# Order of the transposes in the expert stage: the second four logit transposes move between the first-half dispatch transposes, and the combine exponentials move one step later on ScalarE

## The chip, the cores and the metric

The kernel runs on one core of one Trainium2 chip. The metric is device time in microseconds (us) of one execution. Three runs of the kernel before gave 2463.66, 2465.01 and 2466.85 us; their median is 2465.01. The profiled execution took 2465.73 us, of which 2463.8 us lie between its first and its last instruction (the span).

Five engines work side by side, each through its own list of instructions, in order: TensorE (PE in the profile, its weight loads PEld), VectorE (DVE), ScalarE (ACT), GpSimd (POOL) and SyncE (SP), which starts transfers. They are joined by semaphores alone. An instruction whose semaphore has not come up holds everything behind it on its engine.

## The reference, cut to what matters

Three stages follow each other, for 8 batches of 544 rows (512 tokens from `x`, 32 text rows) of 192 features. The change lies in the third, a soft mixture of 4 experts with 256 slots each (1024 columns in all):

```python
logits = einsum('bnd,esd->bnes', x, phi)           # x: layer-normed rows
dispatch = softmax(logits, axis=1)                 # over the rows n
combine = softmax(logits.reshape(B, N, E * S), axis=-1)   # over the 1024 columns
slots = einsum('bnd,bnes->besd', x, dispatch)
h = gelu(einsum('besd,edh->besh', slots, w1) + b1)
y = einsum('besh,ehd->besd', h, w2) + b2
out = einsum('besd,bnes->bnd', y, combine)
```

Ahead of it stand a Fourier tokenizer and an attention of 12 heads, each with its own code, which the change does not touch. All arithmetic is float32; a product in float32 is made from high and low parts (`..h`, `..l`) in a faster format.

## The kernel before, in words

The expert stage is `ffn_phase`. It loops over 8 batches (`Fori(0, NB)`), and each engine walks in each batch through the same list of units that `ffn_order` returns (L996). The list is written out by hand; there is no planner. For every unit each engine has its own branch: TensorE makes the product or the transposes of the unit into one of 4 PSUM slots, and ScalarE and VectorE read the slot. Unit number k in the list uses slot k mod 4, so TensorE may begin unit k only when the last reader of unit k-4 is done (`slot_free`, L1128, with the readers in `released`, L1106).

The units that the change and the prediction speak of, in the order of their work. Rows come in five tiles t (four of 128 rows, one of 32), the 1024 columns in eight tiles m of 128, and in two halves a.

- `("L", t, a)`: logits of row tile t, column half a. VectorE takes the maximum of the slot (`ff_nmh`, L1275), ScalarE then copies the slot to `logit` (L1212).
- `("LT", m)`: TensorE transposes column tile m of `logit` (5 transposes, L1391; all logits of that half must be copied out first). VectorE takes the maximum over the 544 rows (`ff_nmd`, L1296); ScalarE waits for it and writes the exponential to `disp` with its sum (L1216, an ACTIVATE and a short read of the accumulator). Then the reciprocal of the sum is taken on VectorE (L1097) and the tile is scaled by it (L1103), tiles 0, 4 and 5 on GpSimd, the others on VectorE. On VectorE these last steps hang behind chosen units (the table `done`, L1315): tile 4 behind `("LT", 5)`, tile 5 behind `("LT", 6)`, tiles 6 and 7 behind `("LT", 7)`.
- `("DT", t, a)`: TensorE transposes half a of the scaled dispatch weights back for row tile t (4 transposes, L1406). ScalarE copies the slot to its high part (L1227; for the tile of 32 rows two copies, L1226 and L1227), and VectorE, once that copy is there, subtracts it from the slot for the low part (L1291).
- combine exponentials (L1242 to L1246): five exponentials over 1024 columns each on ScalarE, from `logit`, which belong to no unit of their own. In the kernel before they stand behind the branch of `("LT", 7)`.
- `("SL", d, a)`: the product of the rows with the dispatch weights of half a, for feature part d (13 matmuls of 512 columns, L1354). It waits for the low part of all five row tiles of `("DT", t, a)` (L1411) and for its slot. VectorE (a = 0) or ScalarE (a = 1) rounds the slot, VectorE takes the rest.
- `("CT", m)`: transposes of the combine weights, copied out by VectorE.
- `("H", e, part)`, `("Y", e)`, `("O", t)`, `("TR", m)`: the experts' two products, the output and the transposes for the next batch.

The first-half dispatch transposes and the second four logit transposes do not depend on each other: the first use column tiles 0 to 3, the second 4 to 7.

Of the kernel before, what the change touches and what calls it, by code (L numbers as in the profile page):

```python
# [28 lines left out]
NTILE = len(TQ)  # L29
# [16 lines left out]
NM = ES // P  # L46
# [391 lines left out]
def take_wait(eng, taken):  # L438

    eng.sem_inc(taken, 1)  # L440
# [555 lines left out]
def ffn_order():  # L996

    order = [("L", t, 0) for t in range(NTILE)]
    order += [("L", 0, 1), ("LT", 0), ("LT", 1), ("LT", 2), ("L", 1, 1), ("LT", 3), ("L", 2, 1), ("L", 3, 1), ("L", 4, 1)]
    order += [("DT", t, 0) for t in range(NTILE)]
    order += [("LT", 4), ("LT", 5), ("LT", 6), ("LT", 7), ("SL", 0, 0), ("SL", 1, 0)]
    order += [("DT", t, 1) for t in range(NTILE)]
    order += [("CT", 0), ("CT", 1), ("CT", 2), ("SL", 0, 1), ("CT", 3), ("CT", 4), ("SL", 1, 1)]
    order += [("CT", 5), ("CT", 6), ("CT", 7)]
    for e in range(NE):
        order += [("H", e, 0), ("H", e, 1)] + ([("Y", e - 1)] if e else [])  # L1010
    return order + [("TR", 0), ("TR", 1), ("Y", NE - 1)] + [("O", t) for t in range(NTILE)]


def ffn_phase(nc, sem, h, lead, aps):


    b1_d, w2_d, b2_d, out_d = aps
    shared_rows = lead.rows
    order = ffn_order()
    NU = len(order)  # L1020
    at = {u: i for i, u in enumerate(order)}
# [3 lines left out]
    with ExitStack() as ctx:  # L1025
# [86 lines left out]
        def slot(u):  # L1112
            return slots[at[u] % 4]

        def dispatch(t, a):


            if t == NTILE - 1:
                return dt_low[0:NT, t, :]
            return dt0[0:TQ[t], t, :] if a == 0 else dt1[0:TQ[t], t, HS:ES]  # L1120

        def full_wait(eng, it, u):
            if ahead(it):
                eng.wait_ge(pro_full, u[1] + 1)
            else:
                full.wait(eng, it, at[u] + 1)
# [23 lines left out]
        @block.sync  # L1150
        def _(sp):
            sp.dma_start(b1[:, :], b1_d).then_inc(b_in, 16)
            sp.dma_start(b2[:, :, :].rearrange("p e d -> p (e d)"), b2_d[:, 0:(NE - 1) * D]).then_inc(b_in, 16)
            sp.dma_start(b2_last[:, :], b2_d[:, (NE - 1) * D:]).then_inc(b_in, 16)
            sp.dma_start(w2[:, :, :, :].rearrange("p e m d -> p (e m d)"), w2_d).then_inc(w2_in, 16)
            sent.start(sp)
            with sp.Fori(0, NB) as b:
                main = out_d[bass.ds(b, 1), 0:NX, :].rearrange("o (t p) d -> p (o t) d", p=P)
                tail = out_d[bass.ds(b, 1), NX:N, :].rearrange("o n d -> (o n) d")
                rows = h[:, bass.ds(b * NTILE, NTILE - 1), :]  # L1160
                last = rows_of(h, b, NTILE - 1)
                fin_ok.wait(sp, b, NTILE)
                take_wait(sp, taken)
                sp.dma_start(main, rows).then_inc(sent.sem, 16)
                sp.dma_start(tail, last).then_inc(sent.sem, 16)

            sp.wait_ge(sent.sem, (NB + 1) * 32)
# [14 lines left out]
        @block.scalar  # L1182
        def _(act):
            for s in (hn_high, logit_out, comb_ok, disp_exp, dt_out, sl_h, hid_ok):
                s.start(act)
            tr_h.start(act, 2)
            def high(b, u):
                full_wait(act, b, u)
                act.activation((x1h if u[1] else x0h)[:, :], slot(u)[:, 0:N], ACT.Copy).then_inc(tr_h.sem, 1)

            high(-1, ("TR", 0))
            high(-1, ("TR", 1))

            act.wait_ge(const_ok, 4)
            act.wait_ge(b_in, 48)
            with act.Fori(0, NB) as b:
                for u in order:
                    kind = u[0]
                    if kind == "TR":
                        high(b, u)  # L1200
                    elif kind == "L":
                        t, tq = u[1], TQ[u[1]]
                        cs = slice(u[2] * HS, (u[2] + 1) * HS)

                        if u[2] == 0:

                            full.wait(act, b, at[u] + 1)
                            if t == NTILE - 1:
                                act.activation(hn_h[2 * NT:3 * NT, t, :], hn[0:NT, t, :], ACT.Copy)
                            act.activation(hn_h[0:tq, t, :], hn[0:tq, t, :], ACT.Copy).then_inc(hn_high.sem, 1)  # L1210
                        half_max.wait(act, b, nth[u])
                        act.activation(logit[0:tq, t, cs], slot(u)[0:tq, 0:HS], ACT.Copy).then_inc(logit_out.sem, 1)  # L1212
                    elif kind == "LT":
                        m = u[1]
                        maxd.wait(act, b, m + 1)
                        act.activation(disp[:, m, :], slot(u)[:, 0:N], ACT.Exp, bias=nmd[:, m:m + 1],  # L1216
                                       accum_out=sumd[:, m:m + 1]).then_inc(disp_exp.sem, 1)
                    elif kind == "DT":
                        t, a = u[1:]
                        if a == 1 and t < NTILE - 1:  # L1220

                            comb_ok.wait(act, b, t + 1)
                            take_wait(act, taken)
                        full.wait(act, b, at[u] + 1)
                        if t == NTILE - 1:
                            act.activation(dt_low[NT:2 * NT, t, :], slot(u)[0:NT, 0:HS], ACT.Copy)  # L1226
                        act.activation(dispatch(t, a), slot(u)[0:TQ[t], 0:HS],  # L1227
                                       ACT.Copy).then_inc(dt_out.sem, 1)
                    elif kind == "SL" and u[2] == 1:
                        cs = slice(u[2] * HS, (u[2] + 1) * HS)  # L1230
                        full.wait(act, b, at[u] + 1)
                        act.activation((s1h if u[1] else s0h)[:, cs], slot(u)[:, 0:HS], ACT.Copy).then_inc(sl_h.sem, 1)
                    elif kind == "H":
                        e, part = u[1:]
                        full.wait(act, b, at[u] + 1)
                        ms = range(4) if part == 0 else range(4, FM)
                        for m in ms:
                            last = act.activation(hid[:, e % 2, m, :], slot(u)[:, (m - ms[0]) * NS:(m - ms[0] + 1) * NS],  # L1238
                                                  ACT.Gelu_apprx_tanh, bias=b1[:, e * FM + m:e * FM + m + 1])
                        last.then_inc(hid_ok.sem, 1)  # L1240

                    for i in (range(NTILE) if u == ("LT", NM - 1) else ()):  # L1242
                        tq = TQ[i]
                        maxc.wait(act, b, 1)
                        act.activation(comb[0:tq, i, :], logit[0:tq, i, :], ACT.Exp, bias=nmc[0:tq, i:i + 1],  # L1245
                                       accum_out=sumc[0:tq, i:i + 1]).then_inc(comb_ok.sem, 1)  # L1246
# [267 lines left out]
```

## Time and profile before

| What | Value |
|---|---|
| median of 3 runs | 2465.01 us |
| profiled execution | 2465.73 us |
| its span | 2463.8 us |
| PE busy | 2333.4 us, 95% |
| DVE busy | 1758.8 us, 71% |
| ACT busy | 1438.6 us, 58% |
| POOL busy | 296.2 us, 12% |
| mean granted TensorE clock | 0.993 of full |
| DMA, mean over the span | 46 GB/s |

A busy time is the time in which an engine has an instruction of the program in work; its share is taken over all three stages, which have different limits. The expert stage fills the last 710 us of the span: from its first logit product at 1754.93 us to the end. Windows below are in us from the span's start. The batch from 2108.50 us on is the one that is read closely; the others have the same shape.

### The profile page before, as it was taken

The numbers are of one execution on the slowest core, as the hardware profiler recorded it, in microseconds if no ns is written. First come the engines' busy times: TensorE is split into PE (matmuls) and PEld (weight loads), VectorE is DVE, ScalarE is ACT, GpSimd is POOL, SyncE is SP. The second block draws the span as 40 slices with busy tenths as digits, with TensorE's granted clock in tenths as the row PEclk, the third lists the DMA queues.
The fourth block names the chain that finished last, engine by engine and source line by source line (L and its number), as shares of the span: only waits on it lengthen the run. The fifth ranks groups of instructions, "written<-read, shape, count | busy, mean of one in ns | idle before, by whom it ended". The sixth has DMA issues, their size and how long they took to land. (4 is left out here: it accounts for less than half of the span.)

```text
span 2463.8 us, 44044 instructions
## 1 busy us (share of the span) xinstructions
PE 2333.4 (95%) x15802; PEld 2191.1 (89%) x15802; DVE 1758.8 (71%) x3187; ACT 1438.6 (58%) x2958; POOL 296.2 (12%) x410
## 2 busy tenths in 40 slices
PE   8899999998999999999999999999899999999999
PEld 8899999997898989989898998988697798789788
DVE  9999888895787877787787778778636535644643
ACT  4344344452787777777777777777635435434542
POOL 3400000011011111111111111111201001000100
PEclk9899999998999999999999999999999999999999
DMA  6300000001322323222222322234100000000000
GB/s 220 111 21 17 21 17 17 21 24 43 71 53 66 71 48 71 51 67 57 64 68 48 70 57 61 57 71 137 72 6 2 7 7 0 7 7 0 7 7 7
DMA packets 70206, 112.56 MB, mean 46 GB/s; under 512 B 24896, under 2 KB 29632, under 8 KB 68672
## 3 DMA queue, kind: packets, MB, share of 16 engines
q1 hardware_dynamic: 67136, 100.40, 15.9%
q0 software_dynamic: 2944, 10.49, 1.4%
q8 instruction: 78, 1.28, 0.2%
q14 instruction: 48, 0.39, 0.1%
HBM read 32.78 MB, written 9.63 MB: 17 GB/s over the span
## 5 line engine op out<-in xcount | busy, mean ns | idle before, releaser
L358 PE MATMUL tok_acc<-tok_w,tok_feat 128*128 128x192 f32 x3456 | 570.5, 329 | 20.7 <-ACT tok_feat L295 10.0
L358 PEld LDWEIGHTS tok_acc<-tok_w,tok_feat 128*128 128x128 f32 x3456 | 568.1, 192 | 22.6 <-issue 10.2
L752 ACT ACTIVATE at_pt_h<-at_bank 128x512 fp32r<-128x512 f32 (+2 forms) x576 | 303.8, 542 | 105.2 <-PE at_bank L952 66.6
L829 DVE TENSOR_REDUCE at_negmax<-at_slot 128x1 f32<-128x544 f32 (+1 forms) x432 | 308.7, 717 | 67.1 <-PE at_slot L931 52.6
L836 DVE TENSOR_TENSOR at_pt_l<-at_bank,at_pt_h 128x512 fp32r<-128x512 f32 (+1 forms) x432 | 281.1, 655 | 79.1 <-ACT at_pt_h L752 75.4
L952 PE MATMUL at_bank<-ident,at_prob 128*128 128x128 f32 (+1 forms) x1920 | 289.1, 274 | 28.1 <-DVE at_pt_h L836 18.0
L745 ACT ACTIVATE at_prob<-at_slot,at_negmax 128x544 f32<-128x544 f32 x384 | 272.4, 710 | 44.7 <-DVE at_negmax L829 41.3
L709 POOL TENSOR_TENSOR h<-at_scaled,h 128x192 f32<-128x192 f32 (+1 forms) x288 | 162.8, 593 | 942.4 <-issue 942.4
L964 PE MATMUL at_o<-at_pt_h,at_v_s 128*128 128x272 f32 x960 | 264.5, 309 | 0.0
L952 PEld LDWEIGHTS at_bank<-ident,at_prob 128*128 128x128 f32 (+1 forms) x1920 | 210.4, 131 | 57.2 <-issue 47.7
L930 PE MATMUL at_slot<-at_k_s,at_q_s 128*128 128x272 f32 x768 | 228.0, 316 | 30.4 <-ACT at_prob L745 16.8
L295 ACT ACTIVATE tok_feat<-tok_turn 128x1024 f32<-128x1024 f32 x96 | 101.6, 1058 | 239.1 <-PE tok_acc L358 183.7
L931 PE MATMUL at_slot<-at_k_z,at_q_s 128*128 128x272 f32 x768 | 207.1, 288 | 0.0
L257 DVE SCALAR_TENSOR_TENSOR tok_turn<-tok_x,tok_freq,tok_whole 128x512 f32<-128x512 f32 x240 | 181.0, 795 | 36.4 <-ACT tok_feat L298 16.6
L967 PE MATMUL at_o<-at_pt_l,at_v_s 128*128 128x272 f32 x768 | 204.3, 288 | 0.0
L930 PEld LDWEIGHTS at_slot<-at_k_s,at_q_s 128*128 128x128 f32 x768 | 145.0, 189 | 41.8 <-ACT at_prob L745 25.1
L964 PEld LDWEIGHTS at_o<-at_pt_h,at_v_s 128*128 128x128 f32 x960 | 174.4, 188 | 4.0 <-DVE at_pt_h L836 1.3
L984 PE MATMUL at_slot<-at_wo,at_o_s 128*128 128x192 f32 x768 | 142.6, 329 | 6.4 <-ACT at_o_s L756 6.4
L931 PEld LDWEIGHTS at_slot<-at_k_z,at_q_s 128*128 128x128 f32 x768 | 145.4, 189 | 0.0
L967 PEld LDWEIGHTS at_o<-at_pt_l,at_v_s 128*128 128x128 f32 x768 | 145.1, 189 | 0.0
L1238 ACT ACTIVATE ff_hid<-ff_slot,ff_b 128x256 f32<-128x256 f32 x192 | 73.6, 482 | 110.0 <-PE ff_slot L1354 110.0
L984 PEld LDWEIGHTS at_slot<-at_wo,at_o_s 128*128 128x128 f32 x768 | 122.7, 190 | 10.5 <-issue 8.0
(193 smaller groups left out, 4574.7 us busy)
## 6 DMA issues: line engine op xcount, KB each, us to landing
at_k_s<-at_qk_h SPq DMA_DIRECT2D x192, 136.0 KB, 2.4
at_q_s<-at_qk_h SPq DMA_DIRECT2D x96, 136.0 KB, 2.4
at_q_s<-at_q_l SPq DMA_DIRECT2D x96, 136.0 KB, 2.4
at_k_z<-at_k_l SPq DMA_DIRECT2D x96, 136.0 KB, 2.4
tok_x<-in_x_dram SPq DMA_DIRECT2D x40, 256.0 KB, 2.6
tok_w<-in_w_tok_dram SPq DMA_DIRECT2D x4, 1152.0 KB, 10.4
out_dram<-h SPq DMA_DIRECT2D x8, 384.0 KB, 2.7
at_stage<-in_w_qkv_dram SPq DMA_DIRECT2D x2, 1152.0 KB, 13.9
```

The lines of the kernel that those rows point to most:

```text
L257: dve.scalar_tensor_tensor(turn[:, s, jj, :], x[:, c, :], freq[:, j:j + 1], whole[:, jj, :], ALU.mult, ALU.subtract).then_inc(turn_ok.sem, 1)
L358: last = pe.matmul(acc[t][:, 0:D], feat[:, s, kind, jj, t * P:(t + 1) * P], w[:, k, :], start=(k == 0), stop=(k == NKU - 1))
L745: act.activation(dst.rearrange("p (a n) -> p a n", a=2), slot_view(b, step, tq, HALF), ACT.Exp, bias=negmax[0:tq, n, i:i + 1], accum_out=r ...
L752: last = act.activation(dst, src, ACT.Copy)
L829: dve.tensor_reduce(negmax[0:tq, n, i:i + 1], slot_view(b, step, tq, HALF), AXXY, ALU.max, negate=True).then_inc(max_ok.sem, 1)
L836: last = dve.tensor_tensor(dst, src, high.bitcast(F32), ALU.subtract)
L930: pe.matmul(slot[0:tq, a, 0:HALF], q_s[:, par, e, q], k_s[:, par, e, k], start=True, stop=False)
L931: last = pe.matmul(slot[0:tq, a, 0:HALF], q_s[:, par, e, q], k_z[:, par, e, k], start=False, stop=True)
L952: last = pe.transpose(bank[0:kw, t * P:(t + 1) * P], prob[:, n % 2, t, (i - 1) * P:(i - 1) * P + kw], ident[:, :])
L964: last = pe.matmul(o_ps[:, a, 0:HALF], v_s[:, t, n, :], pt_h[:, t, q], start=(t == 0), stop=(t == NTILE - 1))
L967: last = pe.matmul(o_ps[:, a, 0:HALF], v_s[:, t, n, :], pt_l[:, t, q], start=False, stop=False)
L984: last = pe.matmul(dst, o_s[:, rows], wo[:, n, :], start=True, stop=True)
```

## The change

Two edits, in the list and in one condition. In `ffn_order` the five units `("DT", t, 0)` and the four units `("LT", 4)` to `("LT", 7)` stood one group behind the other; now they alternate, and `("DT", 4, 0)` closes the row. On ScalarE the five combine exponentials hung on `("LT", 7)`; now they hang on `("DT", 4, 0)`, which again is the last unit ahead of `("SL", 0, 0)`. As the list is one for all engines, TensorE, VectorE and ScalarE all change their order, and with it the slots that the nine units use. No instruction of work is added or removed.

```diff
     order = [("L", t, 0) for t in range(NTILE)]
     order += [("L", 0, 1), ("LT", 0), ("LT", 1), ("LT", 2), ("L", 1, 1), ("LT", 3), ("L", 2, 1), ("L", 3, 1), ("L", 4, 1)]
-    order += [("DT", t, 0) for t in range(NTILE)]
-    order += [("LT", 4), ("LT", 5), ("LT", 6), ("LT", 7), ("SL", 0, 0), ("SL", 1, 0)]
+    order += [u for t in range(4) for u in (("DT", t, 0), ("LT", 4 + t))]
+    order += [("DT", 4, 0), ("SL", 0, 0), ("SL", 1, 0)]
     order += [("DT", t, 1) for t in range(NTILE)]
...
-                    for i in (range(NTILE) if u == ("LT", NM - 1) else ()):
+                    for i in (range(NTILE) if u == ("DT", NTILE - 1, 0) else ()):
                         tq = TQ[i]
                         maxc.wait(act, b, 1)
                         act.activation(comb[0:tq, i, :], logit[0:tq, i, :], ACT.Exp, bias=nmc[0:tq, i:i + 1],
```

ScalarE in the kernel before, from the first dispatch copy of a batch to the combine exponentials. L1227 and L1226 are the copies of the high part, L1216 the exponentials of the logit transposes, L1245 those of the combine weights; rows that only set registers are left out.

```order
L1227 ACTIVATE ff_dt0<-ff_slot2 128x512 [waits ff_full]
L1227 ACTIVATE ff_dt0<-ff_slot3 128x512 [waits ff_full]
L1227 ACTIVATE ff_dt0<-ff_slot0 128x512 [waits ff_full]
L1227 ACTIVATE ff_dt0<-ff_slot1 128x512 [waits ff_full]
L1226 ACTIVATE ff_rows_or_low<-ff_slot2 32x512 [waits ff_full]
L1227 ACTIVATE ff_rows_or_low<-ff_slot2 32x512
L1216 ACTIVATE ff_disp,ff_sumd<-ff_slot3,ff_nmd 128x544 [waits ff_maxd]
L1216 ACTIVATE ff_disp,ff_sumd<-ff_slot0,ff_nmd 128x544 [waits ff_maxd]
L1216 ACTIVATE ff_disp,ff_sumd<-ff_slot1,ff_nmd 128x544 [waits ff_maxd]
L1216 ACTIVATE ff_disp,ff_sumd<-ff_slot2,ff_nmd 128x544 [waits ff_maxd]
L1245 ACTIVATE ff_comb,ff_sumc<-ff_logit,ff_nmc 128x1024 [waits ff_maxc] x4
```

The same place on ScalarE with the change:

```order
L1227 ACTIVATE ff_dt0<-ff_slot2 128x512 [waits ff_full]
L1216 ACTIVATE ff_disp,ff_sumd<-ff_slot3,ff_nmd 128x544 [waits ff_maxd]
L1227 ACTIVATE ff_dt0<-ff_slot0 128x512 [waits ff_full]
L1216 ACTIVATE ff_disp,ff_sumd<-ff_slot1,ff_nmd 128x544 [waits ff_maxd]
L1227 ACTIVATE ff_dt0<-ff_slot2 128x512 [waits ff_full]
L1216 ACTIVATE ff_disp,ff_sumd<-ff_slot3,ff_nmd 128x544 [waits ff_maxd]
L1227 ACTIVATE ff_dt0<-ff_slot0 128x512 [waits ff_full]
L1216 ACTIVATE ff_disp,ff_sumd<-ff_slot1,ff_nmd 128x544 [waits ff_maxd]
L1226 ACTIVATE ff_rows_or_low<-ff_slot2 32x512 [waits ff_full]
L1227 ACTIVATE ff_rows_or_low<-ff_slot2 32x512
L1245 ACTIVATE ff_comb,ff_sumc<-ff_logit,ff_nmc 128x1024 [waits ff_maxc] x4
```

The four exponentials moved up, each one behind a copy; three of the copies and the pair for the small tile now stand behind an exponential that waits for VectorE's maximum (`ff_maxd`).

VectorE in the kernel before, from the first low part of the half on. L1291 is the low part of a dispatch tile, which waits for ScalarE's copy (`ff_dt_out`); L1296 is the maximum of a logit transpose, L1097 the reciprocal.

```order
L1291 TENSOR_TENSOR ff_rows_or_low<-ff_slot2,ff_dt0 128x512 [waits ff_dt_out]
L1291 TENSOR_TENSOR ff_rows_or_low<-ff_slot3,ff_dt0 128x512 [waits ff_dt_out]
L1291 TENSOR_TENSOR ff_rows_or_low<-ff_slot0,ff_dt0 128x512 [waits ff_dt_out]
L1291 TENSOR_TENSOR ff_rows_or_low<-ff_slot1,ff_dt0 128x512 [waits ff_dt_out]
L1291 TENSOR_TENSOR ff_rows_or_low<-ff_slot2,ff_rows_or_low 32x512 [waits ff_dt_out]
L1296 TENSOR_REDUCE ff_nmd<-ff_slot3 128x1 [waits ff_full]
L1296 TENSOR_REDUCE ff_nmd<-ff_slot0 128x1 [waits ff_full]
L1097 RECIPROCAL ff_rd<-ff_sumd 128x1 [waits ff_disp_exp]
L1296 TENSOR_REDUCE ff_nmd<-ff_slot1 128x1 [waits ff_full]
```

The same place on VectorE with the change:

```order
L1291 TENSOR_TENSOR ff_rows_or_low<-ff_slot2,ff_dt0 128x512 [waits ff_dt_out]
L1296 TENSOR_REDUCE ff_nmd<-ff_slot3 128x1 [waits ff_full]
L1291 TENSOR_TENSOR ff_rows_or_low<-ff_slot0,ff_dt0 128x512 [waits ff_dt_out]
L1296 TENSOR_REDUCE ff_nmd<-ff_slot1 128x1 [waits ff_full]
L1097 RECIPROCAL ff_rd<-ff_sumd 128x1 [waits ff_disp_exp]
L1291 TENSOR_TENSOR ff_rows_or_low<-ff_slot2,ff_dt0 128x512 [waits ff_dt_out]
L1296 TENSOR_REDUCE ff_nmd<-ff_slot3 128x1 [waits ff_full]
L1097 RECIPROCAL ff_rd<-ff_sumd 128x1 [waits ff_disp_exp]
L1291 TENSOR_TENSOR ff_rows_or_low<-ff_slot0,ff_dt0 128x512 [waits ff_dt_out]
L1296 TENSOR_REDUCE ff_nmd<-ff_slot1 128x1 [waits ff_full]
```

The maxima moved between the low parts; from the second pair on, each maximum stands behind a low part that waits for ScalarE. The low part of the small tile, the last of the half, now comes behind the scaling of tiles 6 and 7.

## Rows read from the trace of the kernel before

**Rows 1.** The chain that ended last, in order of time: start us, us, what.
```profile
1754.93 7.19 PE ff_slot L1354 x20
...
2108.50 4.84 PE ff_slot L1354 x20
...
2196.30 4.84 PE ff_slot L1354 x20
```

**Rows 2.** Busy time by stretch of one batch: stretch, length, engines' busy us, PEclk.
```profile
2123.61:2131.19 7.58, 5.54 (x40) 4.12 (x41) 5.98 (x12) 5.45 (x11) 0.00 (x0) 1.00 0.00 0
2143.18:2196.30 53.12, 53.12 (x358) 50.58 (x358) 16.07 (x45) 14.14 (x30) 1.43 (x2) 1.00 0.00 0
```

**Rows 3.** Timeline of TensorE: start us, us, instruction, [idle before <-releaser].
```profile
2129.51 0.74 PE L1391 MATMUL ff_slot<-ident,ff_logit 128*128 128x128 f32 x5 [0.30 <-DVE ff_rows_or_low L1291]
2131.19 0.47 PE L1354 MATMUL ff_slot<-ff_dt,ff_hn_h 128*128 128x512 f32 x1 [0.95 <-ACT ff_disp L1216]
...
2137.30 1.47 PE L1406 MATMUL ff_slot<-ident,ff_disp 128*128 128x128 f32 x12
2139.21 0.63 PE L1406 MATMUL ff_slot<-ident,ff_disp 128*128 128x128 f32 x4 [0.44 <-DVE ff_s1l L1312]
2140.35 0.60 PE L1406 MATMUL ff_slot<-ident,ff_disp 128*32 128x128 f32 x4 [0.51 <-DVE ff_rows_or_low L1291]
...
2143.18 0.47 PE L1354 MATMUL ff_slot<-ff_dt,ff_hn_h 128*128 128x512 f32 x1 [0.30 <-DVE ff_rows_or_low L1291]
```

**Rows 4.** Timeline of ScalarE, same batch.
```profile
2121.36 0.71 ACT L1216 ACTIVATE ff_disp<-ff_slot,ff_nmd 128x544 f32<-128x544 f32 x1 [0.82 <-DVE ff_nmd L1296]
...
2122.06 0.59 ACT L1212 ACTIVATE ff_logit<-ff_slot 128x512 f32<-128x512 f32 x1
...
2125.08 2.01 ACT L1227 ACTIVATE ff_dt<-ff_slot 128x512 fp32r<-128x512 f32 x4
2127.31 0.59 ACT L1226 ACTIVATE ff_rows_or_low<-ff_slot 32x512 fp32r<-32x512 f32 x1 [0.22 <-PE ff_slot L1406]
2127.91 0.59 ACT L1227 ACTIVATE ff_rows_or_low<-ff_slot 32x512 fp32r<-32x512 f32 x1
2130.00 0.71 ACT L1216 ACTIVATE ff_disp<-ff_slot,ff_nmd 128x544 f32<-128x544 f32 x1 [1.51 <-DVE ff_nmd L1296]
...
2133.10 1.14 ACT L1245 ACTIVATE ff_comb<-ff_logit,ff_nmc 128x1024 f32<-128x1024 f32 x1
...
2138.76 2.00 ACT L1227 ACTIVATE ff_dt<-ff_slot 128x512 fp32r<-128x512 f32 x4
```

**Rows 5.** Timeline of VectorE, same batch.
```profile
2125.69 2.48 DVE L1291 TENSOR_TENSOR ff_rows_or_low<-ff_slot,ff_dt 128x512 fp32r<-128x512 f32 x4 [0.93 <-ACT ff_dt L1227]
2128.53 0.68 DVE L1291 TENSOR_TENSOR ff_rows_or_low<-ff_slot,ff_rows_or_low 32x512 fp32r<-32x512 f32 x1 [0.36 <-ACT ff_rows_or_low L1227]
...
2138.22 0.69 DVE L1312 TENSOR_TENSOR ff_s1l<-ff_slot,ff_s1h 128x512 fp32r<-128x512 f32 x1
2139.37 2.48 DVE L1291 TENSOR_TENSOR ff_rows_or_low<-ff_slot,ff_dt 128x512 fp32r<-128x512 f32 x4 [0.45 <-ACT ff_dt L1227]
```

**Rows 6.** L1296 in the whole run: duration ns min/median/max, first and last start.
```profile
L1296 DVE TENSOR_REDUCE ff_nmd<-ff_slot x64: 709/716/727, 1765.7 to 2395.0; 128x1 f32<-128x544 f32 x64
```

**Rows 7.** Stretches at the lower clock, columns as in rows 2.
```profile
84.43:87.40 2.97, 2.97 (x9) 2.97 (x10) 2.81 (x4) 1.06 (x1) 0.43 (x1) 0.50 0.57 174
95.90:101.05 5.15, 5.15 (x16) 5.15 (x17) 4.84 (x8) 2.82 (x5) 1.04 (x2) 0.50 0.45 154
606.94:613.05 6.11, 6.11 (x20) 6.11 (x21) 0.58 (x2) 0.87 (x2) 0.00 (x0) 0.50 0.00 0
```

**Rows 8.** TensorE's timeline at the start of those stretches.
```profile
84.43 4.31 PE L358 MATMUL tok_acc<-tok_w,tok_feat 128*128 128x192 f32 x16 [3.55 <-ACT tok_feat L302]
95.90 1.33 PE L358 MATMUL tok_acc<-tok_w,tok_feat 128*128 128x192 f32 x3 [7.16 <-ACT h L311]
...
606.94 0.56 PE L930 MATMUL at_slot<-at_k_s,at_q_s 128*128 128x272 f32 x1 [10.93 <-DMA at_k_z<-at_k_l]
```

## The prediction

> **What bounds the kernel now.** I read the chain that ended last first, since it shows whose time counts. In the expert stage it repeats from batch to batch: the logit products start at 2108.50 and again at 2196.30, so a batch takes 87.80 us [rows 1], and there are 8 batches. What lengthens or shortens one batch counts eight times.
>
> Next I split a batch into stretches by busy time, to see where TensorE sets the pace. From 2143.18 to the next batch it is busy 53.12 of 53.12 us; from 2123.61 to 2131.19, the place of the change, only 5.54 of 7.58 us [rows 2]. So the change acts in a stretch in which TensorE waits for ScalarE and VectorE, and a delay made there is not caught up later, since the tail is filled by TensorE alone. A gain is bounded by the 2.04 us of waiting.
>
> Last come the timelines of the three engines. In the kernel before they work in bulk: ScalarE makes four dispatch copies in a row from 2125.08, 2.01 us in all [rows 4]; VectorE follows with four low parts in 2.48 us, then the fifth [rows 5]; then come the maxima, and the exponentials from 2130.00. The slot product (the reader should look for the first L1354 with `ff_dt`) starts at 2131.19, 0.95 us late, when the exponential of column tile 4 frees its slot [rows 3].
>
> **The change, part by part.** Nothing is added or removed; the cost is in what waits behind what.
>
> *The pairs.* ScalarE's list is now copy 0, exponential 4, copy 1, exponential 5, and so on; VectorE's is low part 0, maximum 4, low part 1, maximum 5. An exponential waits for its maximum; the maximum stands behind a low part; the low part waits for its copy; the copy stands behind the previous exponential. That closes a ring: the two engines no longer overlap but take turns. One round, from copy to copy:
>
> - copy started to low part started: 0.61 (2125.08 in rows 4 to 2125.69 in rows 5);
> - low part started to the next VectorE instruction started: 0.60 (four take 2.48, one 0.68, so (2.48 - 0.68) / 3) [rows 5];
> - the maximum: 0.72 [rows 6];
> - handing over: 0.03 (a copy from 2127.91 for 0.59 in rows 4, its low part at 2128.53 in rows 5);
> - exponential started to the next ScalarE instruction started, the accumulator read included: 0.70 (2121.36 to 2122.06) [rows 4].
>
> Sum 2.66 us. The first copy still starts at 2125.08, because everything ahead of it stands as before. Four rounds put the pair of copies of the small tile at 2125.08 + 10.64 = 2135.72. Its second copy follows 0.60 later (2127.31 to 2127.91) [rows 4], the low part 0.62 after that (2127.91 to 2128.53) [rows 4, 5], taking 0.68, and TensorE starts 0.30 after its end [rows 3]: 2135.72 + 0.60 + 0.62 + 0.68 + 0.30 = 2137.92. The slot product needs all five low parts, so it starts there and not at 2131.19: 6.73 us later.
>
> *What I cost at nothing here.* TensorE's transposes lie beside the ring. The tightest is that of column tile 4: the last logit copy ends about where the first dispatch copy begins, at 2125.1 [rows 4], so with 0.30 of start and 0.74 of transposing [rows 3] it is there at about 2126.2, and VectorE asks for it at 2125.69 + 0.60 = 2126.29. Were it late, each 0.1 us would cost 0.1 us a batch. The slots are free in time: the last logit transpose waits for the exponential of tile 5, done at about 2130.5, and is asked for at 2134.3. The scalings of tiles 6 and 7 on VectorE, now ahead of the last low part, fall into its wait for the pair of copies (1.9 us after the last maximum). GpSimd's two scalings start earlier and are done earlier. No DMA moves.
>
> *Given back.* In the kernel before ScalarE's combine exponentials, 2133.10 to 2138.76, hold the second-half copies, which start at 2138.76 although TensorE began to transpose for them at 2137.30 [rows 3, 4]. Now they run from about 2136.8 to 2142.5, under the two slot products (6.11 us, 2131.19 to 2137.30), which end at 2144.03. So they hold nothing any more. What is late next is VectorE: its low part of the second slot product moves from 2138.22 to 2144.95, and the first low part of the second half can follow 0.60 later, at 2145.55, against 2139.37 before [rows 5]: 6.18 later. The transposes of the small tile (2140.35) and the next slot product (2143.18) wait for this row of low parts [rows 3] and move by the same 6.18. From there on TensorE is full, so a batch grows by 6.18 us, and eight by 49.4 us.
>
> *The clock.* TensorE's last transposes of the half wait for low part 2 (2125.69 + 2 x 2.66 + 0.69) and end at about 2132.6. Then TensorE is idle until 2137.92, some 5.3 us, and in the 5 us ahead it has only four groups of transposes of 0.6 to 0.74 us. In this trace idle times of 3.55, 7.16 and 10.93 us [rows 8] were each followed by a stretch at a granted clock of 0.50, that is 1.2 GHz in place of 2.4 [rows 7]; the waits of the expert stage, up to 0.95 us [rows 3], left it at 1.00 [rows 2]. The slot products then lie on the path and run at half speed for a while, so half of the stretch is lost: 2.97 / 2 = 1.49, 5.15 / 2 = 2.58, 6.11 / 2 = 3.06 [rows 7]; the first logit products of the stage, which also start after a wait, take 7.19 instead of 4.84, a loss of 2.35 [rows 1]. The trace does not show a gap of 5.3 us. Its price lies between nothing (the clock holds) and 3.06; 5.3 is midway between 3.55 and 7.16, so I take midway between their prices, 2.0 us. Eight times 2.0 is 16.0 us.
>
> The Trainium skill, page "TensorE: Matmul & The Clock Gate", section "What's actually happening", says it from the other side: "the default state is throttled, and activity releases the throttle". By that rule a long wait of TensorE's is paid twice, once as a wait and once in the slow products behind it; without it the sum would end at the 49.4 us. The trace agrees where TensorE waited 3.55 us or longer, and no row of it has a gap like the new one between steady products.
>
> *Sum.* On the profiled execution's own 2465.73 us: 49.4 + 16.0 = 65.4, so 2531.1 us. The median of the runs is 0.7 below that execution, so I predict 2530.4 us, 2.7% slower.
>
> **The rivals.**
>
> 1. The ring is there, but the clock holds. For it: the scattered transposes may count as activity. Against: rows 7 and 8. Time: 2465.0 + 49.4 = 2514.4 us.
> 2. It gets faster: exponential 4 starts at 2125.08 + 0.61 + 0.60 + 0.72 + 0.03 = 2127.04 and not at 2130.00, so the slot that the first slot product waits for is free three microseconds earlier, and the combine exponentials leave the path of the second half. For it: that exponential is what ended the longest wait, 0.95 us [rows 3]. All of the 2.04 us of waiting gone would be 8 x 2.04 = 16.3, so 2448.7 us. It decides if the fifth low part is done by about 2130.9 as well; the ring puts its end at 2137.6, since it stands behind four rounds. Only if the copies did not stand behind the exponentials could it hold.
> 3. The delay is mostly hidden, because the second half waited for ScalarE anyway. Then only the move of the combine exponentials counts, 2133.10 to 2136.8: 8 x 3.7 = 29.6, so 2494.6 us. Against: the slot products end at 2144.03, behind the exponentials' end at 2142.5, and TensorE has them all to do.
> 4. The alternation evens out and nothing moves, 2465 us. Against: all three lists do change, and bulk work of two engines that overlapped is cut into turns.
>
> **How the numbers follow.** Forecast (ring and clock) 0.76; clock holds 0.17; mostly hidden 0.04; faster 0.02; no change 0.01. A measurement of this kernel can tell about 0.2%, 5 us, from no change: slower 0.97, same 0.01, faster 0.02. The forecast alone reaches from 2514.4 + 8 x 1.49 = 2526.3 to 2514.4 + 8 x 3.06 = 2538.9. A tenth of a microsecond in each round's sum is 8 x 4 x 0.1 = 3 us, which I add at both ends, and the range takes in rival 1: 2511 to 2542 us.
>
> **What would show it.** ScalarE's exponentials L1216 of tiles 5 to 7 and copies L1227 should alternate 2.66 us apart, each exponential after an idle time of about 1.4 us put down to VectorE's maximum L1296; VectorE's low parts should wait about 1.3 us for the copy. The first slot product should wait some 5 us for the low part of the small tile, no longer for the exponential. The combine exponentials should lie under the slot products, and the second half should move by 0.5 us less than the first slot product did. The batch should take 94.0 us at full clock, about 96 with the granted clock at 0.50 at the start of the slot products. The forecast is wrong if exponentials and copies of different pairs overlap, or if the granted clock stays at 1.00 through the slot products.

## The result, and the profile after

The changed kernel takes 2528.38 us (median of 4 runs, 2527.17 to 2529.57) against 2465.05 us for the kernel before in the same comparison: a ratio of 1.0255, 95% interval 1.0241 to 1.027. The forecast was 2530.4 us, in a range of 2511 to 2542. The profiled execution of the change took 2527.49 us, 61.8 us more than that of the kernel before.

The chain that ended last, changed kernel, in order of time (start us, us, what):

```profile
2139.12 4.84 PE ff_slot L1354 x20
2168.57 7.79 PE ff_slot L1354 x26
...
2234.71 4.84 PE ff_slot L1354 x20
```

A batch now lasts 2234.71 - 2139.12 = 95.59 us, where rows 1 have 87.80: 7.79 us more, and eight times that is 62.3 us. The whole difference is in this stage. The batch from 2139.12 answers to the one from 2108.50 before; 30.62 us lie between their clocks.

ScalarE's timeline in that batch (the numbers in brackets are the idle time before and who ended it), in answer to [rows 4]:

```profile
2155.69 0.57 ACT L1227 ACTIVATE ff_dt<-ff_slot 128x512 fp32r<-128x512 f32 x1
2157.65 0.71 ACT L1216 ACTIVATE ff_disp<-ff_slot,ff_nmd 128x544 f32<-128x544 f32 x1 [1.39 <-DVE ff_nmd L1296]
...
2158.35 0.59 ACT L1227 ACTIVATE ff_dt<-ff_slot 128x512 fp32r<-128x512 f32 x1
2160.33 0.71 ACT L1216 ACTIVATE ff_disp<-ff_slot,ff_nmd 128x544 f32<-128x544 f32 x1 [1.39 <-DVE ff_nmd L1296]
...
2161.03 0.59 ACT L1227 ACTIVATE ff_dt<-ff_slot 128x512 fp32r<-128x512 f32 x1
2163.01 0.71 ACT L1216 ACTIVATE ff_disp<-ff_slot,ff_nmd 128x544 f32<-128x544 f32 x1 [1.39 <-DVE ff_nmd L1296]
```

VectorE's timeline of the same stretch, in answer to [rows 5]:

```profile
2156.29 0.69 DVE L1291 TENSOR_TENSOR ff_rows_or_low<-ff_slot,ff_dt 128x512 fp32r<-128x512 f32 x1 [0.93 <-ACT ff_dt L1227]
2156.90 0.71 DVE L1296 TENSOR_REDUCE ff_nmd<-ff_slot 128x1 f32<-128x544 f32 x1
2158.97 0.69 DVE L1291 TENSOR_TENSOR ff_rows_or_low<-ff_slot,ff_dt 128x512 fp32r<-128x512 f32 x1 [1.36 <-ACT ff_dt L1227]
2159.58 0.71 DVE L1296 TENSOR_REDUCE ff_nmd<-ff_slot 128x1 f32<-128x544 f32 x1
...
2167.74 0.68 DVE L1291 TENSOR_TENSOR ff_rows_or_low<-ff_slot,ff_rows_or_low 32x512 fp32r<-32x512 f32 x1 [0.40 <-ACT ff_rows_or_low L1227]
```

Read the two fences together, by time: copy 2155.69, low part 2156.29, maximum 2156.90, exponential 2157.65, next copy 2158.35. Each instruction releases the next or stands directly ahead of it on its engine, the copies are 2.66 and 2.68 us apart, and in every round ScalarE is idle for 1.39 us and, from the second round on, VectorE for about 1.3. Before, the copies were half a microsecond apart (four in 2.01 us).

TensorE's timeline, from the last transposes of the first half on, in answer to [rows 3]:

```profile
2162.68 1.01 PE L1406 MATMUL ff_slot<-ident,ff_disp 128*32 128x128 f32 x4
2168.57 0.77 PE L1354 MATMUL ff_slot<-ff_dt,ff_hn_h 128*128 128x512 f32 x1 [4.87 <-DVE ff_rows_or_low L1291]
...
2176.18 1.47 PE L1406 MATMUL ff_slot<-ident,ff_disp 128*128 128x128 f32 x12
2178.09 1.19 PE L1406 MATMUL ff_slot<-ident,ff_disp 128*128 128x128 f32 x8 [0.44 <-DVE ff_s1l L1312]
2179.28 1.96 PE L1397 MATMUL ff_slot<-ident,ff_comb 128*128 128x128 f32 x15
2181.57 0.47 PE L1354 MATMUL ff_slot<-ff_dt,ff_hn_h 128*128 128x512 f32 x1 [0.33 <-DVE ff_rows_or_low L1291]
```

The first slot product starts 29.45 us into the batch; before it was 22.69. What it waits for has changed: the low part of the small tile, for 4.87 us, in place of the exponential, for 0.95. The stretches around it (length, busy us of PE, PEld, DVE, ACT, POOL, then the granted TensorE clock), in answer to [rows 2]:

```profile
2154.24:2168.57 14.33, 6.32 (x41) 4.54 (x41) 8.43 (x18) 8.37 (x17) 3.29 (x2) 0.76 0.00 0
2168.57:2171.80 3.23, 3.23 (x8) 2.55 (x9) 0.00 (x0) 3.23 (x7) 0.00 (x0) 0.50 0.00 0
...
2181.57:2234.71 53.14, 53.14 (x358) 50.58 (x358) 16.05 (x45) 14.14 (x30) 1.43 (x2) 1.00 0.00 0
```

TensorE is busy for 6.32 us in the stretch of the change, where it was 5.54 before, but spread over 14.33 us and not 7.58. The first 3.23 us of the slot products run at 1.2 GHz. The tail of the batch is untouched: 53.14 us, full.

### The profile page after: what moved, and what is told of

Its sections match the earlier page's. It is cut to its first block and busy times, and to the rows that moved or that the text cites. A ratio compares the mean times of both kernels' runs of the same rounds, so it can differ in the third digit from the quotient of the medians.

```text
span 2525.6 us, 44044 instructions
## 1 busy us (share of the span) xinstructions
PE 2348.2 (93%) x15802; PEld 2200.0 (87%) x15802; DVE 1753.2 (69%) x3187; ACT 1442.9 (57%) x2958; POOL 295.8 (12%) x410
```

## The experiments

The profiles of these kernels are read in batches from the middle of the stage, and places are given as us from the batch's first logit product, so that they can be set beside each other: the first slot product stands at 22.69 before and at 29.45 with the change. Ratios are to the kernel before, run beside them.

**The ring cut on ScalarE.** The changed kernel, in which ScalarE alone walks a list with three pairs exchanged. The lines of the expert stage have numbers higher by 4 in this kernel.

```diff
+            act_order = list(order)
+            for t in range(3):
+                i = act_order.index(("LT", 4 + t))
+                act_order[i:i + 2] = [act_order[i + 1], act_order[i]]
             with act.Fori(0, NB) as b:
-                for u in order:
+                for u in act_order:
```

> The changed kernel, with one edit on ScalarE alone: copy 1, 2 and 3 of the first half stand one place earlier, ahead of the exponential that each stood behind (copy 0, copy 1, exponential 4, copy 2, exponential 5, copy 3, exponential 6, exponential 7, copies of the small tile). TensorE, VectorE and the slots stay as in the change. Theory (a ring of copy, low part, maximum and exponential makes ScalarE and VectorE take turns): the ring is cut, pairs overlap, the first slot product starts about 2134.4 on the clock of the batch read closely (before 2131.2, change 2138.0), a batch is 2.7 us longer than before, so 2465 + 21.6 = 2487 us with the clock at 1.00, up to 2500 if the remaining idle time of some 3.4 us still lowers it. Rival (TensorE's order and the slots make the delay): nothing changes on TensorE, so 2528 us as with the change.

Measured: 2500.15 us, ratio 1.0139 (1.0122 to 1.0156). VectorE's timeline (batch from 2034.20):

```profile
2051.36 0.69 DVE L1295 TENSOR_TENSOR ff_rows_or_low<-ff_slot,ff_dt 128x512 fp32r<-128x512 f32 x1 [0.93 <-ACT ff_dt L1231]
2051.97 0.71 DVE L1300 TENSOR_REDUCE ff_nmd<-ff_slot 128x1 f32<-128x544 f32 x1
2052.84 0.69 DVE L1295 TENSOR_TENSOR ff_rows_or_low<-ff_slot,ff_dt 128x512 fp32r<-128x512 f32 x1 [0.15 <-ACT ff_dt L1231]
2053.45 0.71 DVE L1300 TENSOR_REDUCE ff_nmd<-ff_slot 128x1 f32<-128x544 f32 x1
2054.15 0.67 DVE L1295 TENSOR_TENSOR ff_rows_or_low<-ff_slot,ff_dt 128x512 fp32r<-128x512 f32 x1
```

VectorE's list is that of the change, word for word, and its waits of 1.3 us are gone. The low parts are 1.3 to 1.5 us apart and not 2.68. The first slot product starts at 25.69 (2059.89), 3.0 us later than before, where 3.2 was expected. TensorE's order and the slots are those of the change, so the rival falls in its strong form: 3.76 of the 6.76 us go with ScalarE's list alone. The 3.0 us that stay lie with VectorE's list and TensorE's, which this run does not part; the one place where TensorE still holds ScalarE, 0.88 us ahead of the second copy, leaves 0.15 us of waiting on VectorE. This batch lasts 91.88 us, 4.08 more than before, of which 1.55 are slower slot products (7.84 us on the chain, 6.29 at full clock). The pair takes 7.84 to 8.58 us in all eight batches, so of the remaining 34 us some 20 belong to the order and some 14 to the clock.

**The first edit alone.** The changed kernel, with the old condition.

```diff
-                    for i in (range(NTILE) if u == ("DT", NTILE - 1, 0) else ()):
+                    for i in (range(NTILE) if u == ("LT", NM - 1) else ()):
```

> The first edit alone: the alternation, with the combine exponentials left behind the unit of the last logit transpose, ahead of the copies of the small tile. Theory: the five exponentials (5.66 us) now come between the fourth round and the last copies, so the first slot product starts 5.66 us later than with the change; a batch is 6.18 + 5.66 = 11.84 us longer than before plus 1.5 to 3 us for the clock: 2572 to 2584 us. Rival (the loss of the change comes from the move of the combine exponentials, and the alternation is neutral): about 2465 us.

Measured: 2582.39 us, ratio 1.0471 (1.0454 to 1.0489). ScalarE's and TensorE's timelines (batch from 2065.51):

```profile
2092.07 0.72 ACT L1216 ACTIVATE ff_disp<-ff_slot,ff_nmd 128x544 f32<-128x544 f32 x1 [1.39 <-DVE ff_nmd L1296]
2092.78 1.14 ACT L1245 ACTIVATE ff_comb<-ff_logit,ff_nmc 128x1024 f32<-128x1024 f32 x1
...
2098.55 0.59 ACT L1226 ACTIVATE ff_rows_or_low<-ff_slot 32x512 fp32r<-32x512 f32 x1
...
2100.59 0.77 PE L1354 MATMUL ff_slot<-ff_dt,ff_hn_h 128*128 128x512 f32 x1 [10.73 <-DVE ff_rows_or_low L1291]
```

The five exponentials stand between the fourth round and the last copies, and the first slot product starts at 35.08, 5.63 us behind that of the change. So the alternation is the costlier edit, and next to it the second edit saves 54 us.

**The second edit alone.** The kernel before, with the condition of the change.

```diff
-                    for i in (range(NTILE) if u == ("LT", NM - 1) else ()):
+                    for i in (range(NTILE) if u == ("DT", NTILE - 1, 0) else ()):
```

> The second edit alone: the old order of the units, with the combine exponentials moved behind the last dispatch copy of the first half, now ahead of the exponentials of the second four logit transposes. Theory: the move costs by itself, since the exponential of tile 4, which frees the slot of the first slot product, starts at about 2134.1 instead of 2130.0; the slot product starts 4.05 us later, 0.55 is given back in the second half as the combine exponentials no longer hold the copies there, and TensorE is idle for 5 us, so the clock falls for about 1.6 us a batch: 2465 + 8 x (3.5 + 1.6) = 2506 us, 2493 if the clock holds. Rival (the loss is the alternation's alone): 2465 us.

Measured: 2510.18 us, ratio 1.0177 (1.016 to 1.0194). ScalarE's and TensorE's timelines (batch from 2038.01):

```profile
2057.90 1.13 ACT L1245 ACTIVATE ff_comb<-ff_logit,ff_nmc 128x1024 f32<-128x1024 f32 x1
...
2063.55 0.69 ACT L1216 ACTIVATE ff_disp<-ff_slot,ff_nmd 128x544 f32<-128x544 f32 x1
...
2064.72 0.76 PE L1354 MATMUL ff_slot<-ff_dt,ff_hn_h 128*128 128x512 f32 x1 [4.98 <-ACT ff_disp L1216]
```

The first slot product starts at 26.71, 4.0 us later than before. In the old order the move puts 5.66 us of exponentials ahead of the one that frees the slot, so it has a price there, and its worth depends on the order around it.

**TensorE kept busy.** The changed kernel with 27 products a batch that nothing reads (L1451 in its profile).

```diff
                     last.then_inc(full.sem, 1)
+                    fill = {("DT", 2, 0): 2, ("LT", 6): 2, ("DT", 3, 0): 3, ("LT", 7): 2, ("DT", 4, 0): 18}
+                    for _ in range(fill.get(u, 0)):
+                        pe.matmul(slot(("DT", 4, 0))[:, 512:1024], phi0h[:, 0:P], phi0h[:, 0:512], start=True, stop=True)
```

> The changed kernel with 27 products a batch added on TensorE that nothing reads (128x512 of constant operands into a half of a PSUM slot that is free then), placed where TensorE waits in the rounds (9) and after the last transposes of the half (18, about 4.2 us of the 4.9 us of idle time ahead of the first slot product). Theory (1.6 us a batch is the granted clock at 0.50 after TensorE's long wait): the clock stays at 1.00, the slot products take 6.1 us instead of 7.7, the start of the first one stays where it is, and the time is 2528 - 8 x 1.6 = 2515.5 us. Rival (the slot products are long for another reason, or the fill gets in the way): 2528 us or more.

Measured: 2516.44 us, ratio 1.0204 (1.0187 to 1.0221): more work, and some 12 us less time than the change. Stretches of the batch from 2040.18, columns as above:

```profile
2050.00:2069.64 19.64, 16.57 (x91) 12.05 (x90) 13.03 (x29) 11.86 (x27) 5.24 (x3) 1.00 0.00 0
2069.64:2075.75 6.11, 6.11 (x26) 4.93 (x27) 1.38 (x2) 4.80 (x10) 0.00 (x0) 1.00 0.00 0
```

The first slot product still starts at 29.46, as in the change, but the granted clock stays at 1.00 and the two slot products take 6.11 us, where the change has 7.61 (2168.57 to 2176.18). So 1.5 us a batch are the clock's, and the rest of the loss, some 50 us (2516.44 against 2465.97 for the kernel before beside it), is the order's.

**Two rounds in place of four.** The kernel before, with this list.

```diff
-    order += [("DT", t, 0) for t in range(NTILE)]
-    order += [("LT", 4), ("LT", 5), ("LT", 6), ("LT", 7), ("SL", 0, 0), ("SL", 1, 0)]
+    order += [("DT", 0, 0), ("LT", 4), ("DT", 1, 0), ("LT", 5), ("DT", 2, 0), ("DT", 3, 0), ("DT", 4, 0)]
+    order += [("LT", 6), ("LT", 7), ("SL", 0, 0), ("SL", 1, 0)]
```

The combine exponentials stay behind the last logit transpose.

> The alternation cut to two rounds: dispatch tile 0, logit tile 4, dispatch 1, logit 5, then dispatch 2 to 4 in bulk and logit tiles 6 and 7; the combine exponentials behind the last logit transpose as in the kernel before. Theory (each round costs its 2.66 us from copy to copy, in bulk a copy follows 0.47 us later): copy 2 starts at 2130.40, the last low part ends at 2133.2, the first slot product starts at 2133.5, the combine exponentials end at 2141.0 and hold the second-half copies, a batch is 2.2 us longer: 2466 + 17.6 = 2483 us, up to 2496 if the clock falls in the rounds. Rival (the price is one of alternating at all, not of the rounds): about the same as the change, 2515 us or more.

Measured: 2492.24 us, ratio 1.0105 (1.009 to 1.0121). ScalarE's timeline (batch from 2124.57):

```profile
2143.80 0.59 ACT L1227 ACTIVATE ff_dt<-ff_slot 128x512 fp32r<-128x512 f32 x1
2145.78 0.71 ACT L1216 ACTIVATE ff_disp<-ff_slot,ff_nmd 128x544 f32<-128x544 f32 x1 [1.39 <-DVE ff_nmd L1296]
...
2146.48 1.07 ACT L1227 ACTIVATE ff_dt<-ff_slot 128x512 fp32r<-128x512 f32 x2
```

The second round still lasts 2.68 us (copy 2143.80 to copy 2146.48), and where the alternation ends two copies follow in 1.07 us. The first slot product starts at 25.06, 2.37 later than before, where 2.3 was expected. The batches behind the first last 90.3 to 91.7 us; the longer ones are those in which the clock fell. The price goes with the rounds.

**Towards a better version.** Two kernels take up what the second edit is right about: ScalarE has a free place behind the last dispatch copy, but one of 1.5 us [rows 4]. The first puts one exponential there, in the kernel before.

```diff
-                    for i in (range(NTILE) if u == ("LT", NM - 1) else ()):
+                    for i in {("DT", NTILE - 1, 0): (0,), ("LT", NM - 1): range(1, NTILE)}.get(u, ()):
```

> The kernel before, with one of the five combine exponentials (row tile 0) moved behind the last dispatch copy of the first half; the other four stay behind the last logit transpose. Theory (ScalarE is free there, from 2128.5 to 2130.0 on the clock of the batch read closely, so one exponential of 1.13 us fits, and the combine exponentials hold the second-half copies until 2138.76): the copies start at about 2137.95, the first low part then waits for VectorE's own work until 2138.82, a batch is 0.55 us shorter, 8 x 0.55 = 4.4 us: 2461.5 us against 2466 for the kernel before in these runs. Rival (the second half is bound by the slot products on TensorE, so ScalarE's place there is no limit): 2466 us.

Measured: 2462.18 us, ratio 0.9982 (0.9973 to 0.9992). ScalarE's timeline (batch from 2106.91):

```profile
2126.80 1.13 ACT L1245 ACTIVATE ff_comb<-ff_logit,ff_nmc 128x1024 f32<-128x1024 f32 x1
...
2128.39 0.71 ACT L1216 ACTIVATE ff_disp<-ff_slot,ff_nmd 128x544 f32<-128x544 f32 x1 [0.37 <-DVE ff_nmd L1296]
```

The exponential fits: behind it ScalarE still waits 0.37 us for the maximum, so nothing is pushed back. A batch is 87.40 us, 0.4 shorter (0.55 expected).

The second, the kernel before too, also takes the first slot product off the slot that it waited for, by putting one unit fewer ahead of it.

```diff
-    order += [("LT", 4), ("LT", 5), ("LT", 6), ("LT", 7), ("SL", 0, 0), ("SL", 1, 0)]
+    order += [("LT", 4), ("LT", 5), ("LT", 6), ("SL", 0, 0), ("LT", 7), ("SL", 1, 0)]
...
-                    for i in (range(NTILE) if u == ("LT", NM - 1) else ()):
+                    for i in {("DT", NTILE - 1, 0): (0,), ("LT", NM - 2): (1, 2), ("LT", NM - 1): (3, 4)}.get(u, ()):
```

> The kernel before, with the last logit transpose put behind the first slot product, and the combine exponentials spread: one behind the last dispatch copy, two behind the seventh logit transpose, two behind the eighth. Theory (the first slot product starts at 2131.19 only because its slot waits for the exponential of tile 4; with one unit less ahead it takes the slot of the small dispatch tile, free at 2129.2): the first slot product starts at 2129.5, the second ends at 2136.2 instead of 2137.3, the second-half copies start at 2137.6 instead of 2138.76, the next slot product at 2142.05 instead of 2143.18, a batch is 1.1 us shorter: 2466 - 9 = 2457 us. Rival (the last exponential and scaling are now late and hold the second-half transposes): 2466 us or more. Rival (only the early combine exponential counts): 2461.5 us.

Measured: 2458.98 us, ratio 0.9974 (0.9964 to 0.9984), the fastest of all. Timelines (batch from 2103.89):

```profile
2124.97 0.47 PE L1354 MATMUL ff_slot<-ff_dt,ff_hn_h 128*128 128x512 f32 x1 [0.39 <-DVE ff_rows_or_low L1291]
...
2130.35 0.72 ACT L1216 ACTIVATE ff_disp<-ff_slot,ff_nmd 128x544 f32<-128x544 f32 x1 [0.21 <-DVE ff_nmd L1296]
...
2133.32 2.00 ACT L1227 ACTIVATE ff_dt<-ff_slot 128x512 fp32r<-128x512 f32 x4
```

The first slot product starts at 21.08, 1.61 us earlier than before, but the second-half copies only 0.83 earlier (29.43 against 30.26), as ScalarE has the same work ahead of them and waits 0.21 us for the late maximum. That 0.83 is the gain of a batch (86.97 us), not the 1.1 expected. Its lead over the first of the two, 3.2 us, is within what the intervals leave open; that both beat the kernel before is not.

## Why the prediction was right, and where a step missed

*What bounds.* As read: the loss is made where TensorE waits for the other two, and TensorE's full tail passes it on, 53.14 us against 53.12 [rows 2].

*The ring.* The round was summed to 2.66 us from five rows of other places; it measured 2.66 to 2.68 between the four large copies. From the last of them to the copy of the small tile it was 2.81, and TensorE began 0.15 us after the last low part and not 0.30; these two slips cancel. The first slot product moved by 6.76 us (6.73 forecast). What was costed at nothing held at its tightest place: VectorE takes the maximum of column tile 4 at 2156.90 without a wait. Cutting the ring on one engine and halving its rounds both moved the start as the sum said, so this cause is shown and not only argued. Rivals 2 to 4 would have needed the copies to run ahead or TensorE's delay to be hidden; neither happened. Rival 1 had the clock hold; it fell, and with the clock held by the fill the time was 2516.44 us, where that rival had 2514.4.

*Given back.* Forecast 0.55, measured 0.49: from the first slot product to the next of the second half it is 13.00 us now and 11.99 before, of which 1.50 is the clock. But one step took another way than written. The transposes of the small tile in the second half were to wait for the first low part; they follow those of the fourth tile without a wait (eight transposes in one row at 2178.09), and what sets them is the low part of the second slot product (`ff_s1l`, 0.44 of waiting). Both come from the same VectorE row, so the sum hardly moved.

*The clock.* The term was mis-sized: 2.0 us a batch forecast, 1.50 measured, which is 4 us of the time, a little more than the 3.6 us by which the profiled execution stayed below the forecast for it. The reason given for it did not hold either. I tied the fall to the wait of 5.3 us. In the trace of the change the granted clock is down from 2161.56 on:

```profile
2161.56:2168.57 7.01, 2.07 (x10) 1.11 (x9) 4.63 (x10) 4.20 (x9) 2.29 (x2) 0.50 0.00 0
```

That is 2.1 us before TensorE's last transposes end at 2163.7 and the long wait begins. Ahead of it lie the rounds, with transposes only and single waits of at most 1.08 us. The kernel with two rounds shows that no long wait is needed: behind its first batch TensorE's longest wait in the stage is 1.1 us, and yet the granted clock fell to 0.50 at about 2055.4, among the transposes, and the pair of slot products, 6.29 us on the chain at full clock, grew:

```profile
2057.89 8.26 PE ff_slot L1354 x26
```

The clock also fell in a wait behind transposes in bulk: with the second edit alone it went to 0.50 at about 2064.3, near the end of the wait of 4.98 us. So in the change the long wait did not start the fall, and that a price taken from long waits came near the measured one is in part luck. Which part of the fill kept the clock up in the experiment was not tried.

The page "TensorE: Matmul & The Clock Gate" of the Trainium skill, section "What's actually happening", which I weighed there ("activity releases the throttle"), is borne out: with 27 products that nothing reads the granted clock stays at 1.00 and the kernel is some 12 us faster.

## What to carry to other kernels

When several engines walk one list, an interleaving that looks finer can tie them into a ring: list for each engine what stands directly in front of each waiting instruction, and if A waits for B's item k and B's item k for A's item k, with each behind the other's previous one, the two take turns. Moving one engine's list by one item cuts it; bulk order avoids it. A stretch in which TensorE waits or only transposes now and then, ahead of long products, may have to be priced twice, as a delay and as slow products behind it: here 6.76 and 1.50 us. And work moved into a gap must fit its measured size: one exponential in the 1.5 us gained 0.4 us a batch, all five put the first slot product 4.0 us back.

## What the runs showed of the hardware that was not expected

The clock fell in the change before TensorE had a long wait, among scattered transposes. With the ring cut it fell after the wait was over: TensorE waited 3.42 us until 2059.89, the slot products began at 1.00 and dropped to 0.50 at 2061.16, 1.3 us into dense work:

```profile
2061.16:2064.58 3.42, 3.42 (x10) 2.65 (x9) 0.00 (x0) 3.42 (x8) 0.00 (x0) 0.50 0.00 0
```

In the change the loss was alike in all batches: the chain has the pair of slot products at 7.76 to 7.89 us in each of the eight. With the second edit alone it has 7.64 to 9.05 us, so the price of one batch cannot be carried to another kernel.
